# Attention and feed-forward in one kernel: weights loaded and checked at other turns, the first quad's values taken from their tiles

**Profile.** How to read it: one execution, slowest core, us unless ns; L and a number is a source line. 1 busy time by engine, 2 the same in 40 slices (tenths; PEclk the granted TensorE clock), 3 DMA queues, 4 the chain that set the end, 5 groups by cost and what they waited for, 6 DMA issues and landing times.

```text
span 1266.3 us, 17763 instructions
## 1 busy us (share of the span) xinstructions
PE 1202.3 (95%) x6705; PEld 738.5 (58%) x6705; DVE 637.0 (50%) x1211; ACT 726.7 (57%) x871; POOL 46.5 (4%) x53
## 2 busy tenths in 40 slices
PE   6597999799979997999999999999999999999998
PEld 4132333233323321325888888888888888888886
DVE  7253534353434302533556747656566476565624
ACT  6696999699969997896224234243242342432421
POOL 6001000101010000000000000000000000000000
PEclk9698999899989998998999999999999999999999
DMA  5975868785786777611000101001001011010000
GB/s 187 228 182 185 198 108 191 185 194 97 189 199 122 166 134 155 123 49 59 23 12 29 39 2 34 34 1 48 19 21 47 1 34 34 1 34 1 17 1 18
DMA packets 53339, 107.57 MB, mean 85 GB/s; under 512 B 6790, under 2 KB 23558, under 8 KB 53238
## 3 DMA queue, kind: packets, MB, share of 16 engines
q1 hardware_dynamic: 52956, 105.93, 35.1%
q10 hardware_dynamic: 288, 0.39, 0.1%
HBM read 71.90 MB, written 45.88 MB: 93 GB/s over the span
## 4 chain that ended last, share of the span: by engine, by line
PE 53%; DVE 1%; issue 0%; ACT 0%; POOLq 0%; DVEq 0%
PE ffn_ps L1659 24%; PE ffn_ps L1658 23%; PE ffn_ps L1687 2%; PE ffn_ps L1686 2%; PE side_ps L1642 1%; PE side_ps L1651 0%; DVE ln_stats L1887 0%; DVE zn L1898 0%; DVE zn L1895 0%; DVE zn L1885 0%; PE ffn_ps L1700 0%; PE ffn_ps L1701 0%; DVE ln_mean_var L1889 0%; ACT hid L1772 0%; DVE h_lo L1912 0%
## 5 line engine op out<-in xcount | busy, mean ns | idle before, releaser
L1241 ACT ACTIVATE probs<-s_ps 128x1024 f32<-128x1024 f32 x512 | 476.0, 1115 | 66.1 <-PE s_ps L1088 65.3
L1659 PE MATMUL ffn_ps<-h_lo,W 128*128 128x512 f32 x1024 | 405.9, 396 | 0.0
L1658 PE MATMUL ffn_ps<-h_hi,W 128*128 128x512 f32 x1024 | 403.0, 394 | 0.0
L1100 PE MATMUL y_ps<-probs,v_st 128*17 128x512 f32 x2048 | 278.4, 617 | 29.9 <-DVE y_sb L1266 29.0
L1659 PEld LDWEIGHTS ffn_ps<-h_lo,W 128*128 128x128 f32 x1024 | 192.0, 188 | 47.5
L1088 PE MATMUL s_ps<-q_st,k_st 50*128 50x512 f32 x1024 | 207.5, 472 | 12.8 <-DMA v_st<-v_scr 12.3
L1772 ACT ACTIVATE hid<-ffn_ps,scales 128x512 f32<-128x512 f32 x128 | 81.1, 686 | 240.0 <-PE ffn_ps L1659 235.0
L1658 PEld LDWEIGHTS ffn_ps<-h_hi,W 128*128 128x128 f32 x1024 | 191.9, 187 | 45.7
L1088 PEld LDWEIGHTS s_ps<-q_st,k_st 50*128 50x128 f32 x1024 | 88.5, 189 | 216.8 <-ACT probs L1241 171.2
L1918 DVE CAST h_hi<-hid 128x512 fp32r<-128x512 f32 x128 | 53.5, 418 | 192.8 <-ACT hid L1772 192.6
L1912 DVE TENSOR_TENSOR h_lo<-hid,h_hi 128x512 fp32r<-128x512 f32 x192 | 130.1, 684 | 1.1
(11 more groups left out here) (173 smaller groups left out, 892.8 us busy)
## 6 DMA issues: line engine op xcount, KB each, us to landing
k_st<-qk_scr SPq DMA_DIRECT2D x90, 128.0 KB, 6.4
q_st<-qk_scr SPq DMA_DIRECT2D x90, 128.0 KB, 7.0
w_scr<-ffn_w SPq DMA_DIRECT2D x16, 704.0 KB, 9.0
W<-w_scr SPq DMA_DIRECT2D x16, 704.0 KB, 6.2
y_scr<-y_sb SPq DMA_DIRECT2D x32, 256.0 KB, 2.2
qk_scr<-y SPq DMA_DIRECT2D x24, 256.0 KB, 7.3
qk_scr<-sums SPq DMA_DIRECT2D x24, 256.0 KB, 8.7
v_st<-v_scr SPq DMA_DIRECT2D x16, 272.0 KB, 9.8
```

Source lines behind the costliest of these rows:

```text
L1100: i = pe.matmul(y_ps[32 * j:32 * j + VCOLS, :], v_st[g % 2][:, s, VCOLS * j:VCOLS * (j + 1)], probs[(PAIRS * turn + j // 2) % PROBS][:, j ...
L1241: act.activation(probs[a % PROBS][:, :, :], s_ps[a % 3][:, :, :], ACT.Exp, scale=SCALE)\
L1658: pe.matmul(bank_of(t)[:, :], w, hi[:, k, :].bitcast(form), start=(k == 0), stop=False)
L1659: mm = pe.matmul(bank_of(t)[:, :], w, lo[:, k, :].bitcast(form), start=False, stop=last)
```

**Starting point.**

| | us |
|---|---|
| median of 3 runs | 1269.09 |
| lowest, highest | 1268.47, 1270.46 |
| the profiled execution's own time | 1268.14 |
| its span | 1266.3 |
| TensorE busy (share of the span) | 1202.3 (95%) |
| ScalarE busy | 726.7 (57%) |
| VectorE busy | 637.0 (50%) |
| GpSimd busy | 46.5 (4%) |

**Task.**

```python
q, k, v = (split_heads(binlinear(layernorm(x), W, b)) for W, b in ((Wq, bq), (Wk, bk), (Wv, bv)))
att = softmax(einsum('bhtd,bhsd->bhts', q, k) * scale)          # binlinear: sign(W) * mean|W| of the row
y = einsum('bhts,bhsd->bhtd', att, v)
x = x + layernorm(binlinear(merge_heads(y), Wp, bp))
h = silu(tlin(z, w1, s1)) * tlin(z, w2, s2)                     # z = layernorm(x); tlin: (z @ w.T) * s
h = gelu(tlin(h, h1, sh1)); h = gelu(tlin(h, h2, sh2))
x = x + layernorm(tlin(h, w3, s3))
```

**Modification.** The four weight loads of a batch stand at turns 9, 25, 30 and 41 (before: 5, 18, 30, 42), and their checks at 15, 35, 39 and 50 of the same batch (before: 12, 24, 36 and 51, also of the same batch; the first of the list was the last of the batch). The interleaved projections in batch 0 stand three turns earlier. The first quad's values are loaded into place from the SBUF tiles in which they were computed, and the first `pv` waits for them; before they were stored to scratch and loaded back ahead of the first scores. The stores to scratch, which the batch's later quads need, are issued at the start of the attention stage, and the loads of quad 1 wait for them. Two semaphores of the projection are made one.

```diff
-FIRST_BLOCK = (Places(0, 3, (7, 9), (12, 14, 17, 20), (23, 25), 28), Places(EARLY, LATE, (1, 3), (6, 9, 13, 17), (20, 22), 25))
-SECOND_BLOCK = (Places(27, 29, (31, 33), (35, 38, 41, 44), (47, 49), 52), Places(24, 26, (28, 30), (33, 37, 41, 44), (47, 49), 52))
+FIRST_BLOCK = (Places(0, 2, (4, 6), (9, 12, 15, 17), (20, 22), 25), Places(EARLY, LATE, (1, 3), (6, 9, 13, 17), (20, 22), 25))
+SECOND_BLOCK = Places(24, 26, (28, 30), (33, 37, 41, 44), (47, 49), 52)
 AT_TOP, AT_SPREAD = 54, 57
-AT_W = (5, 18, 30, 42)
-AT_CHECK = (51, 12, 24, 36)
+AT_W = (9, 25, 30, 41)
+AT_CHECK = (15, 35, 39, 50)
...
-FIRST_EXTRA = STACK_LOADS
+FIRST_EXTRA = STACK_LOADS - 1
...
-            def store_v(u):
+            def load_first_v(u):
                 sp.wait_ge(aug_done, u + 1)
-                sp.dma_start(v_rows[0, :, :, TILES * u:TILES * (u + 1), :].rearrange("q p s n -> p q (s n)"),
-                             v_aug[u][:, :, :, :, :].rearrange("p q t j n -> p q (t j n)")).then_inc(v_stored, 16)
+                sp.dma_start(quads.v[0][:, TILES * u:TILES * (u + 1), :],
+                             v_aug[u][:, 0, :, :, :].rearrange("p t j n -> p t (j n)")).then_inc(first.v_loaded, 16)
...
             load_xb(0)
-            sp.wait_ge(first.v_stored, 16 * (BATCH_BLOCKS + 1))
-            load_v(sp, v_scr, quads, 0, 0)
+            for u in range(BATCH_BLOCKS):
+                sp.dma_start(v_rows[0, :, :, TILES * u:TILES * (u + 1), :].rearrange("q p s n -> p q (s n)"),
+                             first.v_aug[u][:, :, :, :, :].rearrange("p q t j n -> p q (t j n)")).then_inc(first.v_stored, 16)
...
                 if b == 0:
+                    sp.wait_ge(first.v_stored, 16 * (BATCH_BLOCKS + 1))
                     load_quad(sp, qk_scr, v_scr, quads, 1, 1)
...
                 pe.wait_ge(probs_ready, PAIRS * (turn + 1))
+                if turn == 0:
+                    pe.wait_ge(first.v_loaded, 16 * BATCH_BLOCKS)
...
-                    if t in AT_CHECK[1:]:
-                        i = len(AT_W) * b + AT_CHECK.index(t) - 1
-                        check_w(2 * i)
-                        check_w(2 * i + 1)
-                    if t == AT_CHECK[0]:
-                        i = len(AT_W) * b + len(AT_W) - 1
+                    if t in AT_CHECK:
+                        i = len(AT_W) * b + AT_CHECK.index(t)
                         check_w(2 * i)
                         check_w(2 * i + 1)
```

More of the change, by code:

```diff
@@ L141 @@
     v_stored: object
+    v_loaded: object
 def x_by_block(x):
@@ L270, in layer @@
                 v_stored=keep.enter_context(nc.semaphore("first_v_stored")),
+                v_loaded=keep.enter_context(nc.semaphore("first_v_loaded")),
             )
@@ L450, in _ @@
             load_rows(sp, 1, LO, 0)
-            store_v(0)
+            load_first_v(0)
             sp.wait_ge(hi_stored, 16 * BATCH_BLOCKS)
@@ L455, in _ @@
             load_rows(sp, 0, LO, 1)
-            store_v(1)
+            load_first_v(1)
             sp.wait_ge(shift_done, 1)
@@ L821, in attention @@
         square_done = sem("pj_square_done")
-        group_done = sem("pj_group_done")
         part_stored = [sem(f"part_stored{i}") for i in range(2)]
@@ L862, in blocks_of @@
             late = min(b - 1, 1)
-            return ((0, BATCH_BLOCKS * (b - 1), FIRST_BLOCK[late]), (1, BATCH_BLOCKS * (b - 1) + 1, SECOND_BLOCK[late]))
+            return ((0, BATCH_BLOCKS * (b - 1), FIRST_BLOCK[late]), (1, BATCH_BLOCKS * (b - 1) + 1, SECOND_BLOCK))
         @block.sync
@@ L1143, in sum_squares @@
                 pe.wait_ge(v_read, CT * (n + 1))
-                pe.wait_ge(square_done, QK * (n + 1))
+                pe.wait_ge(square_done, 2 * QK * (n + 1))
                 for m in range(QK):
@@ L1314, in split_qk @@
                 if k > 1:
-                    dve.wait_ge(square_done, k - 1)
+                    dve.wait_ge(square_done, 2 * (k - 1))
                 dve.tensor_reduce(group_top[:, :], qk[slot][:, :].rearrange("p (a b) -> p a b", b=GROUP), AX.X,
-                                  ALU.max, apply_absolute_value=True).then_inc(group_done, 1)
-                dve.wait_ge(group_done, k)
+                                  ALU.max, apply_absolute_value=True).then_inc(square_done, 1)
+                dve.wait_ge(square_done, 2 * k - 1)
                 if m == 0 and n:
```

**Effect.** Run time went down by 2.9%.

The changed kernel takes 1232.45 us (median of 4 runs, 1229.10 to 1234.57) where the kernel before takes 1268.78 us (1267.65 to 1270.46): 36.3 us less, a ratio of 0.971 with an interval of 0.9682 to 0.9739. The profiled execution took 1234.57 us, with a span of 1232.7 us, so the two traces differ by 33.6 us.

A forecast was written before the change was run, and what follows sets the result against it. ScalarE's exponentials were taken to set the attention stage's pace, TensorE close behind. Stalls 28 us plus start 4 us gave 32 us, so 1269 - 32 = 1237 us, range 1231 to 1246 us.

The forecast's parts named there:

- That VectorE's order makes the stall: Attention stage: VectorE's in-order weight check waits for a late load and holds the copy of y; five times, 29.0 us.
- What a stall costs: Attention stage: ScalarE's loss, about 0.9 us over TensorE's wait, less some 0.5 us idle anyway; 31 us for five.
- What of them would stay: Last batch's late weights near 480 us and first batch's check at a projection split: 3 us left, so 28 us gained.
- The start: First scores, no longer waiting for values loaded back from scratch, begin near 40.5 us instead of 44.8 us: 4 us sooner.
- The rest of the sum: Later loads and all of the feed-forward part: untouched, with no gain or loss counted.
- The way to the other side: Loads at turns 25 and 30 too close, queue late: new stall of some 8 us per batch, about 1272 us; slower 0.03.

**Why the prediction was right.**

The prediction was 1237 us, 32 us below before; the time came to 1232.45 us, 36.3 us below and inside the range. That the sum came so close is in part luck, as two of its terms were too small and their errors pulled against each other. The main cause of the outcome is the one that the prediction named: a check of weights, executed by VectorE in its own order, waited for weights that had not landed, and the copy of a finished half of y stood behind it. With the checks alone moved and all loads left where they were, the kernel took 1235.98 us, against 1267.96 us before; with one load alone moved four turns earlier and the checks left, 1235.93 us. Either end of the wait is enough. Point by point:

- **That VectorE's order makes the stall: right.** Moving only the checks gave 32.0 us though a load of weights still followed a quad's loads at once; so the crowding of the two loads, which the change also ends, was not the cost by itself. The check's own 2.9 us of work ahead of the copy did little harm with that one load moved: nothing at the first place, 0.72 us of TensorE's wait at two others. It is not free everywhere, as the third point shows. The Trainium skill, page "PSUM — Partial Sum Buffer", section "Engine vs sequencer instructions", says that VectorE's queue is strictly first in, first out; the trace agrees, as at the first stall before the change the copy began at 104.23 us, when the check in front of it ended, while TensorE sat idle for 6.44 us.
- **What a stall costs: too small.** The sum took TensorE's wait plus 0.9 us less 0.5 us, 31 us for five. The 0.9 us were read from the first stall alone; ScalarE's five gaps are 32.2 us for TensorE's 29.0 us, which would have made the sum smaller still. But the stretch between two like exponentials that held a TensorE wait of 7.08 us became 9.02 us shorter in the changed kernel (124.88 for 133.90 us). Stretch by stretch, with the turns of loads and checks alone changed the trace is shorter by 9.0, 9.0 and 8.6 us in the first three, and the changed kernel with the first check of a batch moved behind the copy of y is shorter by 10.4 us in the last, which held two stalls (133.56 + 159.92 - 274.36 = 19.12 us for the last two stretches, 8.7 of it in the first of them). That is 37 us for five. ScalarE's gap is only part of it: the turns right behind a stall were slow, with TensorE at a granted clock of 0.52 in the 5 us behind the wait of 7.08 us.
- **What of them would stay: too small as well.** The prediction left 3 us for two stalls that remain, and named both places. In the traces they cost 5 to 6 us each: with the first check moved behind the copy the first stretch became 5.0 us shorter and the last two together 5.9 us (280.26 to 274.36 us). The medians bear this out for the last batch alone: with only batch 0's projections put back to their former turns, which ends batch 0's stall and leaves the last batch's, the kernel took 1232.01 us, and with the check moved, which ends both, 1226.31 us. What batch 0's stall costs in the median is not shown. In the last batch ScalarE's gap grew from 2.94 to 4.56 us: the load was issued at 441.68 us, behind the batch's other loads, and the check waited 15.10 us, until 455.38 us. The one in batch 0 was no wait for weights: it came as a check of 2.9 us right behind a split of a projection that itself had waited 1.85 us for a store, so the copy began at 80.81 us and ScalarE was empty for 3.06 us. The two errors nearly cancel: 37 less some 11 us is close to the 25.6 us that the stretches show, for the 28 us that were forecast.
- **The start: right, and worth less where stalls remain.** The prediction had the first scores at 40.5 us, and they came at 39.62 us, for 44.78 us before. With the values alone taken from their tiles the kernel gained only 2.9 us (1265.10 us): its trace started 5.04 us earlier and lost 3.8 us in later stretches. Of the lead 2.0 us went before the first copy of y, at a granted clock of 0.51 for 0.70 before, and ScalarE's five gaps grew by 2.3 us; why is not shown.
- **The rest of the sum: not foreseen.** In the changed kernel's trace the feed-forward part is 2.9 us shorter. That is the clock, and not the change's doing as far as the runs show: all seven other traces start that part with 7 to 14 slow matmuls, and this one with one. The last section has the numbers.
- **The way to the other side: did not come.** The queue did fall behind as feared, as SyncE waited four times, 24.1 us in all, for scratch copies ahead of loads of weights, but no engine waited for those loads: the one check that still waited, in the last batch, had a load whose issue was not held up by a scratch copy.

In short, 5.2 us at the start, 25.6 us in the attention stage and 2.9 us behind it make the 33.6 us between the traces; the medians lie 36.3 us apart, mostly since the profiled execution was the longest of the changed kernel's four (1234.57 us for a median of 1232.45 us).

The sharpest test came from moving one more number: with the first check of a batch at turn 18 in place of 15, behind the copy instead of ahead of it, and every load unchanged, both remaining gaps went and the kernel took 1226.31 us, below every run of the changed kernel (1229.10 us and more).

**What to carry to other kernels.**

In an engine that works in order, look at what stands behind every wait for a transfer: a check's wait of 13.5 us left ScalarE idle for 2.9 us at one place, and one of 7.1 us left it idle for 7.4 us at another, where the next copy was nearer. Put work that nobody waits for behind the instruction that somebody waits for, not ahead of it, and check that its transfer has landed by the trace's landing, not by the distance in turns. Price a stall by the distance between two like instructions on either side of it, since the slow turns behind it come on top of the wait that the profile shows.

**What the runs showed of the hardware.**

The cost of a stall beyond its wait shows in TensorE's clock. In the kernel before, TensorE's wait of 7.08 us (a line of the timeline) is followed by 5 us at a granted clock of 0.52. After the change three windows surround the stall that is left in the last batch, turn 17. Windows are shown as length, then busy time and instructions of TensorE, its weight loads, VectorE, ScalarE and GpSimd, then granted clock, DMA share, GB/s:

```profile
239.30 1.91 PE L1100 MATMUL y_ps<-probs,v_st 128*17 128x512 f32 x8 [7.08 <-DVE y_sb L1266]
...
239.30:244.30 5.00, 5.00 (x22) 0.98 (x24) 1.33 (x5) 1.94 (x2) 0.00 (x0) 0.52 0.87 298
```

```profile
396.00:458.00 62.00, 58.87 (x396) 16.95 (x395) 10.66 (x19) 60.60 (x66) 2.97 (x2) 1.00 0.73 138
458.00:463.00 5.00, 3.95 (x20) 0.84 (x20) 2.57 (x3) 1.21 (x2) 0.00 (x0) 0.55 0.71 138
463.00:548.20 85.20, 83.17 (x569) 24.78 (x561) 32.56 (x58) 82.02 (x89) 2.43 (x4) 0.99 0.50 98
```

TensorE sat idle from 455.0 to 459.1 us. From 458 to 463 us the granted clock was 0.55 of full speed, near the lower of its two levels, 1.2 GHz, and then nearly full again (0.99). The Trainium skill, page "TensorE: Matmul & The Clock Gate", section "What's actually happening", says that a gate sets the clock by how busy the engine has been of late; these windows agree with it.

Not expected was that the same idle time is followed by different clocks. TensorE sits idle for 2.66 to 2.69 us ahead of the feed-forward part in all eight traces. Before the change its first matmuls then took 0.63 us each up to 588.4 us; after the change they took 0.39 us from the second on. Each line below is the second matmul, with the window of the first 6.13 us:

```profile
583.29 0.63 PE L1659 MATMUL ffn_ps<-x_lo,W 128*128 128x512 f32 x1
...
582.71:588.84 6.13, 6.13 (x14) 4.79 (x15) 0.75 (x1) 2.58 (x4) 0.00 (x0) 0.50 0.36 103
```

```profile
552.33 0.39 PE L1661 MATMUL ffn_ps<-x_lo,W 128*128 128x512 f32 x1
...
552.00:558.13 6.13, 6.13 (x27) 5.09 (x28) 2.41 (x4) 4.31 (x6) 0.00 (x0) 1.00 0.40 120
```

In the same time 14 matmuls began at a granted clock of 0.50 and 27 at 1.00. The feed-forward part took 680.70 us after the change and 682.03 to 683.59 us in the seven others, the more the more slow matmuls it began with: 682.03 us with 7 of them, 682.37 us with 8, 682.38 us with 10 and 683.46 to 683.59 us with 14. So about 3 us of a difference between two single traces of this kernel can be the clock alone.
